# Reordering the root, the state store and two VectorE products in a sequential TTT chain

### What is the reference?

```python
def ln_l2_bwd(x, target, g, b, eps=1e-06):
    mu = x.mean(-1, keepdims=True)
    var = jnp.mean((x - mu) ** 2, -1, keepdims=True)
    std = jnp.sqrt(var + eps)
    xhat = (x - mu) / std
    gxh = (g * xhat + b - target) * g
    return (gxh - gxh.mean(-1, keepdims=True) - xhat * (gxh * xhat).mean(-1, keepdims=True)) / std
...
def step(carry, inp):
    W1c, b1c = carry
    xq, xk, xv, et = inp
    Z1 = xk @ W1c + b1c
    grad = ln_l2_bwd(Z1, xv - xk, gamma, beta)
    attn = jnp.tril(xq @ xk.transpose(0, 1, 3, 2))
    b1_bar = b1c - jnp.tril(et) @ grad
    Z1_bar = xq @ W1c - et * attn @ grad + b1_bar
    last_eta = et[:, :, -1, :, None]
    W1n = W1c - jnp.einsum('bhmd,bhme->bhde', last_eta * xk, grad)
    b1n = b1c - jnp.sum(last_eta * grad, -2, keepdims=True)
    out = xq + layer_norm(Z1_bar, gamma, beta)
    return ((W1n, b1n), out)
```

### What does the change do?

ScalarE takes the root of the sum `sums[:, 3:4]` (the variance) instead of that of its reciprocal, and does so ahead of the state store. VectorE takes `prod` ahead of the reciprocal, then `zr` as z times the reciprocal squared, then `w` as c times the root plus gzc, and `cr` as w times the reciprocal. The factor's scale and bias change places. The values of `cr`, `z_part` and `grad` are algebraically the same, and the number of instructions and waits of each engine is too.

```diff
@@ scalar
                         n = i * (2 * QUAD) + jj
+                        act.wait_ge(S["var_done"], n + 1)
+                        nc.scalar.activation(tiny[:, 1:2], sums[:, 3:4], ACT.Sqrt).then_inc(S["root_done"], 1)
                         act.wait_ge(S["z_ready"], n + 1)
                         act.wait_ge(S["w_stored"], n + 1)
                         store_state(n, jj)
-                        act.wait_ge(S["r2_done"], n + 1)
-                        nc.scalar.activation(tiny[:, 1:2], tiny[:, 0:1], ACT.Sqrt).then_inc(S["root_done"], 1)
                         act.wait_ge(S["root_done"], n + 1)
                         act.wait_ge(S["prod_done"], n + 1)
                         act.wait_ge(S["prod2_done"], n + 1)
-                        nc.scalar.activation(tiny[:, 4:5], sums[:, 0:1], ACT.Identity, scale=tiny[:, 1:2],
-                                             bias=sums[:, 2:3]).then_inc(S["factor_done"], 1)
+                        nc.scalar.activation(tiny[:, 4:5], sums[:, 2:3], ACT.Identity, scale=tiny[:, 1:2],
+                                             bias=sums[:, 0:1]).then_inc(S["factor_done"], 1)
@@ vector
+                        V.scalar_tensor_tensor(out=prod[:, 0:DH], in0=z, scalar=-1.0 / DH, in1=c, op0=ALU.mult, op1=ALU.mult,
+                                               accum_out=sums[:, 2:3]).then_inc(S["prod_done"], 1)
                         dve.wait_ge(S["var_done"], n + 1)
                         V.reciprocal(tiny[:, 0:1], sums[:, 3:4]).then_inc(S["r2_done"], 1)
                         V.tensor_scalar(gzc, gz, -float(DH), sums[:, 1:2], ALU.mult, ALU.add).then_inc(S["gzc_done"], 1)
-                        V.scalar_tensor_tensor(out=prod[:, 0:DH], in0=z, scalar=-1.0 / DH, in1=c, op0=ALU.mult, op1=ALU.mult,
-                                               accum_out=sums[:, 2:3]).then_inc(S["prod_done"], 1)
                         dve.wait_ge(S["r2_done"], n + 1)
+                        V.tensor_scalar(zr, z, tiny[:, 0:1], tiny[:, 0:1], ALU.mult, ALU.mult).then_inc(S["zr_done"], 1)
+                        dve.wait_ge(S["root_done"], n + 1)
                         dve.wait_ge(S["gzc_done"], n + 1)
-                        V.tensor_scalar(w, gzc, tiny[:, 0:1], None, ALU.mult).then_inc(S["w_done"], 1)
-                        dve.wait_ge(S["root_done"], n + 1)
-                        V.tensor_scalar(zr, z, tiny[:, 0:1], tiny[:, 1:2], ALU.mult, ALU.mult).then_inc(S["zr_done"], 1)
+                        V.scalar_tensor_tensor(out=w, in0=c, scalar=tiny[:, 1:2], in1=gzc, op0=ALU.mult,
+                                               op1=ALU.add).then_inc(S["w_done"], 1)
                         dve.wait_ge(S["w_done"], n + 1)
                         dve.wait_ge(S["w_stored"], n + 2)
                         cr = wb[jj % 2][0:RW, 1, 0:DH]
-                        V.scalar_tensor_tensor(out=cr, in0=c, scalar=tiny[:, 1:2], in1=w, op0=ALU.mult,
-                                               op1=ALU.add).then_inc(S["cr_done"], 1)
+                        V.tensor_scalar(cr, w, tiny[:, 0:1], None, ALU.mult).then_inc(S["cr_done"], 1)
                         dve.wait_ge(S["zr_done"], n + 1)
```

### Where does the old version spend its time?

The page is one execution under the profiler, slowest core; times in us unless marked ns, Lnnn a source line. Parts: engine busy times, 40 slices in busy tenths (PEclk is TensorE's granted clock), DMA queues, the critical chain, the costliest instruction groups (busy, mean ns, idle before and its releaser), DMA issues. The chain is left out here.

```text
span 1773.6 us, 30552 instructions
## 1 busy us (share of the span) xinstructions
PE 1222.7 (69%) x6920; PEld 727.1 (41%) x6920; DVE 1372.0 (77%) x6985; ACT 678.3 (38%) x1748; POOL 881.9 (50%) x1519
## 2 busy tenths in 40 slices
PE   4749958577778777867567777777777775543442
PEld 2114423122333332323366666666666663211221
DVE  5744445579898998964278888888888885699996
ACT  3312217664645546420323333333333333122232
POOL 1000001079899898950066666666666662044554
PEclk9759979778989898888655555555555555866665
DMA  2002203000000000010900000000000000000000
GB/s 82 1 0 62 67 5 83 8 0 1 0 1 1 0 0 1 1 54 13 108 1 0 6 6 0 6 3 3 6 0 6 6 0 7 1 4 6 5 5 8
DMA packets 73636, 25.11 MB, mean 14 GB/s; under 512 B 55668, under 2 KB 71014, under 8 KB 73366
## 3 DMA queue, kind: packets, MB, share of 16 engines
q1 hardware_dynamic: 73574, 24.48, 7.0%
HBM read 20.27 MB, written 4.19 MB: 14 GB/s over the span
## 5 line engine op out<-in xcount | busy, mean ns | idle before, releaser
L2168 DVE TENSOR_TENSOR_SCAN ls_st<-ls_a,ls_carry,ls_b_ps 128x512 f32<-128x512 f32 x192 | 234.7, 1265 | 27.3 <-ACT ls_a L2081 27.3
L1981 POOL TENSOR_TENSOR ls_qs<-ls_st,ls_qq 128x1024 f32<-128x1024 f32 x96 | 225.6, 2360 | 34.4 <-DVE ls_st L2168 19.7
L2020 PE MATMUL ls_y_ps<-ls_qs,top_ident 128*128 128x512 f32 x384 | 185.2, 629 | 7.4 <-POOL ls_qs L1981 7.4
L1414 ACT ACTIVATE tc_wb<-tc_state_ps 128x34 f32<-128x34 f32 x257 | 51.2, 199 | 329.1 <-PE tc_state_ps L1402 325.5
L1968 POOL TENSOR_TENSOR ls_a<-ls_sig,ls_nk 128x1024 f32<-128x1024 f32 x72 | 169.5, 2354 | 9.3 <-ACT ls_nk L2066 9.3
L1402 PE MATMUL tc_state_ps<-tc_grad,tc_up 128*64 128x17 f32 x1024 | 162.5, 268 | 0.0
L2081 ACT ACTIVATE ls_a<-ls_a 128x1024 f32<-128x1024 f32 x96 | 100.9, 1055 | 160.6 <-POOL ls_a L1968 124.9
L1402 PEld LDWEIGHTS tc_state_ps<-tc_grad,tc_up 128*64 128x64 f32 x1024 | 152.0, 227 | 0.0
L1390 PE MATMUL tc_p_ps<-tc_wb,tc_ab 128*64 128x17 f32 x512 | 93.7, 264 | 83.1 <-DVE tc_wb L1530 81.4
L1307 POOL COPY tc_raw<-l1t_kT 128x32 f32 (+1 forms) x66 | 18.0, 273 | 224.2 <-PE tc_state_ps L1402 224.2
L1383 PE MATMUL tc_p_ps<-tc_wb,tc_kq 128*64 128x17 f32 x1024 | 108.2, 277 | 30.3 <-ACT tc_wb L1414 30.3
(11 more groups left out here) (431 smaller groups left out, 3671.7 us busy)
## 6 DMA issues: line engine op xcount, KB each, us to landing
l_moe_w<-in_moe_w SPq DMA_DIRECT2D x34, 192.0 KB, 2.3
turned_scratch<-tp_token SPq DMA_DIRECT2D x8, 256.0 KB, 2.3
l1t_rows<-turned_scratch SPq DMA_DIRECT2D x2, 1024.0 KB, 20.3
emb_ids_i<-in_ids SPq DMA_DIRECT2D x1, 1024.0 KB, 4.8
tp_cos<-in_cos SPq DMA_DIRECT2D x4, 256.0 KB, 3.7
tp_sin<-in_sin SPq DMA_DIRECT2D x4, 256.0 KB, 5.0
hidden_scratch<-l1t_zbar SPq DMA_DIRECT2D x8, 128.0 KB, 3.2
l1t_tokens<-hidden_scratch SPq DMA_DIRECT2D x8, 128.0 KB, 2.1
```

What stands on the lines that cost most here:

```text
L1981: nc.gpsimd.tensor_tensor(qs[n % QS][:], st[n % ST][:], qq[:, 2 * p:2 * p + 2, :], ALU.mult).then_inc(S["qs_ready"], 1)
L2020: mm = nc.tensor.matmul(y_ps[:], ident[:], qs[n % QS][:, j, :], start=False, stop=(p == PAIRS_N - 1 and j == 1))
L2168: V.tensor_tensor_scan(st[n % ST][:, j, :], a_[p][:, j, :], b_ps[:, j, :], carry[:, k % NT, 2 * p + j:2 * p + j + 1], ALU.mult, ALU.add).t ...
```

### How long did it take before?

| what | value |
|---|---|
| the profiled execution | 1775.84 us |
| its span | 1773.6 us |
| VectorE busy | 1372.0 us (77%) |
| TensorE busy | 1222.7 us (69%) |
| ScalarE busy | 678.3 us (38%) |
| chain: VectorE copies of z, L1508 | x256, mean 169 ns |
| chain: ScalarE waits with the state store L1414 | 329.1 us, 325.5 of it for TensorE's state update L1402 |
| chain: ScalarE factor L1442 | x256, mean 386 ns |
| chain: ScalarE root L1438 | x256, mean 191 ns |
| chain: reciprocal L1518 | x256, mean 150 ns |

### Faster or slower?

The kernel now needs 1.9% more time.

The changed kernel takes 1810.72 us (median of 4 runs, 1809.8 to 1811.67), the kernel before 1776.72 us beside it: the ratio is 1.0194, with a 95% interval of 1.0181 to 1.0207. The profiled spans are 1807.6 and 1773.6 us, so 34.0 us are to be found.

A forecast was written before the change was run, and what follows sets the result against it. VectorE's list up to cr and the matmuls behind it were taken to bound each of 256 steps; 0.06 to 0.09 us more per step, 15 to 23 us, less up to 3.5, gave about 1793 us, range 1775 to 1804.

The forecast's parts named there:

- The step is set by cr's end, and a root or factor ready earlier gains nothing: TTT chain: the next z copy comes 0.77 us behind cr's end; an earlier factor or root alone gains nothing.
- Prod ahead of the reciprocal pays what was nearly free behind gzc: VectorE's list: prod's move pushes gzc's start from 0.52 to about 0.62 us behind z.
- W starts at 0.97 us: VectorE's list: zr starts at 0.75 us, w after zr's 0.22 us of issue, ending at 1.19.
- The lower bound of 15 us: VectorE's list: zr issues in 0.15 us, w waits for gzc alone, cr starts at 1.27; 0.06 us more per step.
- Cr starts 0.11 us behind the end of w, at 1.27 to 1.30 us behind z: VectorE: cr waits on w just ahead of it; 0.06 to 0.09 us more per step, 15 to 23 us.
- The way to a faster kernel: VectorE: w usable 0.03 us past its end, zr issuing in 0.15; cr at 1.15, near 1762 us; faster: chance 0.15.
- The late cr, once in eight steps, may hide under the new wait and give back up to 3.5 us: TTT chain: cr's 0.11 us late start, once in eight steps, may be hidden, giving back up to 3.5 us.
- PSUM makes the gap: VectorE, gzc to w and w to cr: a PSUM result costs 0.11 us past its end before use.

### Why was the prediction wrong?

The main cause of the loss is that VectorE's product prod, which had been free, now stands ahead of the reciprocal and costs its own 0.12 us in each of the 256 steps. Before, prod stood between gzc and w, and zr between w and cr. In both pairs the second instruction needs the result of the first, and the time from one start to the other (0.32 and 0.37 us) hid the instruction in between. In the changed kernel zr stands between gzc and w and nothing between w and cr, and the two times are 0.33 and 0.35 us, in sum no longer than before. But gzc starts 0.64 us behind the copy of z instead of 0.52, in the mean of all steps, and so cr 1.33 us behind it in most steps, instead of 1.21.

With VectorE's order alone put back, and all of the new algebra and of ScalarE's new order kept, the kernel took 1776.23 us against 1775.66 before (ratio 1.0003); the changed kernel took 1810.72. With prod alone put back behind gzc it took 1801.85 us, as prod and zr then share one such wait and w starts 0.43 us behind gzc; with w alone put back ahead of zr it took 1810.92, as prod still stands ahead of the reciprocal. Each of the two waits hides one instruction, so both are free only with one in each.

The prediction forecast a slower kernel, at 1793 us with a range to 1804. The direction was right, and the size was too small.

- *The step is set by cr's end, and a root or factor ready earlier gains nothing.* This held. The next z is copied 0.77 us behind cr's end before and after the change, though the factor ends 0.18 us earlier after it; and with VectorE's order put back the early root of ScalarE changed nothing (1776.23 us).
- *Prod ahead of the reciprocal pays what was nearly free behind gzc.* This held, and it is the main cause, but it was sized too small: gzc moved by 0.12 us, where 0.10 was taken.
- *W starts at 0.97 us.* It started at 0.98: gzc was 0.02 us later than was taken, and w followed zr by 0.20 us instead of 0.22. The 0.22 was read from zr to cr in the kernel before, where cr also needs w. The lower bound of 15 us had zr issue in 0.15 us and w wait for gzc alone; with prod alone put back, where gzc's result came earlier, w still followed zr by 0.21 us, so this was too hopeful.
- *Cr starts 0.11 us behind the end of w, at 1.27 to 1.30 us behind z.* This is the step that failed, in size and not in kind: cr started at 1.33. Two terms of its sum were too small, prod's place by 0.02 us and the time from w's start to cr's (0.35 us instead of 0.33) by 0.02; zr's issue was too large by 0.02, and the rest is rounding. With that the loss is 0.12 us a step, 0.12 x 256 = 31 us, where 0.06 to 0.09 was forecast. The way to a faster kernel, with w's result usable 0.03 us past its end, did not come about either: cr started 0.12 us past it. A hundredth of a microsecond is worth 2.6 us in a chain of 256 steps, so a range built from durations read to two digits had to be wider on this side.
- *The late cr, once in eight steps, may hide under the new wait and give back up to 3.5 us.* It did not: 32 of the 256 steps have a cr that starts 0.11 us later than in the others, before and after.
- *PSUM makes the gap.* The prediction called the 0.11 us the price of a PSUM result. With w in SBUF the gap from w's end to cr's start was 0.12 us again. The figure held, the reason given for it did not.

Of why one such dependence costs 0.12 us past the end of the first instruction, the Trainium skill ("Perfetto Trace Analysis", "DVE / Act Engine Instruction") says that the reported end of a VectorE instruction is the acknowledgement of its write, and that the semaphore's update becomes visible only after that. The traces agree in direction: in the runs where nothing stands between, the user starts 0.11 us (gzc to w) and 0.12 us (w to cr) behind the reported end. No run here shows the update itself.

The Trainium skill ("VectorE: DVE Perf Modes", "The DRAIN you can't avoid") also says that eight tensor copies took the same time with a semaphore behind each as with one behind the last, since the pipe drains after each copy anyhow. Here a wait for the neighbour is not free: instructions that need nothing of the one ahead start 0.08 to 0.21 us after it (reciprocal to gzc 0.08; zr to w 0.21, with prod alone put back), dependent neighbours 0.33 to 0.35. The measurement decides.

### What carries over to other kernels?

In a chain of tiny dependent instructions on one in-order engine, list each pair of producer and consumer on the path and see what stands between them; one independent instruction there can be free, and elsewhere it can be paid in full, as prod was with 0.12 us a step. Taking such a filler out does not shorten the wait, its own issue is paid where it lands, and a second filler in one wait is not hidden, so two moves have to be tried in all four combinations before one of them is blamed. Algebra that makes a scalar ready sooner on another engine gains nothing unless that scalar is what the last wait ended on.

### What did the runs show of the hardware?

The price of a dependence was not the same everywhere. Square, which reads the copy of z, started 0.03 us behind its end, and prod2, which reads gz, 0.04 us behind the end of gz's accumulator read; each has another instruction in between, so the price is at most that. W and cr, which take a scalar from a tile, started 0.11 to 0.13 us behind the end of what they wait for, w also where zr stood in between. Whether the scalar or the kind of producer makes the difference was not tried.

With w of the changed kernel put in SBUF instead of PSUM it took 1824.7 us. There a VectorE tensor-scalar instruction of 64x16 f32 from SBUF to SBUF (cr) took up to 0.43 us with GpSimd beside it, in all steps but the first two, where it took 0.54 and 1.61 (0.23 alone), while the same instruction from PSUM stayed at 0.23 with GpSimd beside it. The Trainium skill ("GPSIMD Engine Reference", "Specifications") says that GpSimd's SBUF interfaces are shared with VectorE and that VectorE instructions in a two-port mode contend for them. The trace agrees that the two contend, with 95 of 256 steps above 0.3 us, all of them with GpSimd busy; it does not show the mode of cr. In 127 of the 128 steps with GpSimd busy beside it, cr ended 0.03 us behind the end of a GpSimd instruction, as if it were held until then. The 33 of them with a cr under 0.3 us fit this: in 31 the GpSimd instruction ended 0.22 us behind cr's start, and cr took 0.24 to 0.25 us.
